# Second batch's norm on ScalarE with its projections ahead of the scores, causal masks in row halves, four slots of probabilities, and a new order of work

### Which function is being tuned?

```python
xn = _layernorm(x)                                  # (2, 1024, 256)
q, k, v = xn @ wq, xn @ wk, xn @ wv                 # 16 query heads, 4 key heads of 16
q, k = apply_rope(q), apply_rope(k)
attn = softmax(where(causal, -inf, q @ k.T / sqrt(16)))
attn_out = (attn @ v) @ wo
scores = xn @ router_w.T                            # 8 experts, the best 2 of them
routed = (silu(xn @ w1[e]) * (xn @ w3[e])) @ w2[e]  # 64 wide each, weighted and summed
return x + attn_out + sum(routed)
```

### Which lines change?

- **Norm of the second batch.** VectorE keeps the statistics of the first batch (four n for eight) and its first four norms. For the second batch ScalarE makes the statistics (N, "spread"): one activation with a sum for the negative mean, one square with a sum. GpSimd makes 1/deviation and the shift for all eight tiles at once (R, "deviations"). ScalarE makes twelve norms (z of tiles 4 to 15) as `scale * x + shift`.
- **Turned tiles.** The bf16 copy moves from GpSimd to ScalarE, which reads PSUM twice.
- **Projections of the second batch** (J, "projected"): the product goes to a bank of the other three, ScalarE copies 320 columns to a new tile `PJ` and takes values and router scores out; the rotation (q, "rotated") is done by GpSimd from `PJ`, four operations, some time later. In TensorE's string 15 of 16 x and 7 of 8 J stand ahead of the first s, and 20 m where 14 stood.
- **Masks.** `HIDE` has 64 columns, `SHOW_TO` two unit matrices for 64 rows each, built by GpSimd in the upper 64 partitions and copied by a DMA of SP to the lower 64. A diagonal step has four products of 64 rows and 256 columns in place of two of 128 rows and 512.
- **Slots.** `RING` is 4.
- **Weights.** The largest absolute weight takes one reduction in place of two and a third operation.
- **Order.** All five strings are new. SP's begins with eight k in place of six.

```diff
-RING = 3
+RING = 4
...
-FILLED_S = dict(turned=1, scores=1, flat=1)
+FILLED_S = dict(turned=1, projected=1, scores=1, flat=1)
...
-    ("DVE", "z"): range(QT),
-    ("POOL", "z"): range(QT, TILES),
+    ("ACT", "z"): range(CQ, TILES),
...
+            sp.wait_ge(ruled, 7)
+            sp.dma_start(MASKS[ROWS:P], MASKS[0:ROWS]).then_inc(halved, 16)
...
+                elif kind == "deviations":
+                    pool.wait_ge(squares, QT)
+                    g.tensor_scalar(SQUARES[:], SQUARES[:], 1.0 / D, LN_EPS, ALU.mult, ALU.add).then_inc(ve2, 1)
+                    pool.wait_ge(ve2, 1)
+                    g.tensor_tensor(RSTD[:, QT:TILES], SQUARES[:], NHALF[:], ALU.pow).then_inc(spread, 1)
+                    pool.wait_ge(spread, 1)
+                    g.tensor_tensor(SHIFT[:, QT:TILES], LESS[:], RSTD[:, QT:TILES], ALU.mult).then_inc(shift2, 1)
+                elif kind == "rotated":
+                    pool.wait_ge(v_spread, n + 1)
...
+                    g.tensor_tensor(rc, pj, cos, ALU.mult)
+                    g.tensor_tensor(rr[:, :, 0:half], pj[:, :, half:HD], sin[:, :, 0:half], ALU.mult)
+                    g.tensor_tensor(rr[:, :, half:HD], pj[:, :, 0:half], sin[:, :, half:HD], ALU.mult).then_inc(crossed, 1)
+                    pool.wait_ge(crossed, n - QT + 1)
+                    g.tensor_tensor(QK[:, n % 2], RC[:, n % 2], RR[:, n % 2], ALU.add).then_inc(turned_on, 1)
...
+                    a.copy(XT[:, n % 2], turned).then_inc(xt_sb, 1)
+                    a.copy(XNB[:, :, n * P:(n + 1) * P], turned).then_inc(xb_sb, 1)
+                elif kind == "spread":
...
+                    a.activation(SPARE[:], X[:, QT + n, :], ACT.Copy, scale=-1.0 / D, accum_out=LESS[:, n:n + 1]).then_inc(less, 1)
+                    act.wait_ge(less, n + 1)
+                    a.activation(SPARE[:], X[:, QT + n, :], ACT.Square, bias=LESS[:, n:n + 1], accum_out=SQUARES[:, n:n + 1]
+                                 ).then_inc(squares, 1)
+                elif kind == "norm":
...
+                    a.activation(XN[:, n % 4], X[:, n, :], ACT.Identity, bias=SHIFT[:, n:n + 1], scale=RSTD[:, n:n + 1]
+                                 ).then_inc(xn[1], 1)
...
+                        act.wait_ge(pk_ps, n + 1)
+                        a.copy(PJ[:, n], bank(step)[:, 0:QK_COLS])
...
-                        if diagonal:
-                            hide = HIDE[:].unsqueeze(1).broadcast_to([P, CQ, P])
-                            t_.matmul(bank(step, h), IDB[:], hide, start=True, stop=False, skip_group_check=True)
+                    if diagonal:
...
+                        for half in range(2):
+                            for h in range(PILE):
+                                rows = slice(ROWS * h, ROWS * (h + 1))
+                                keys = bank(step, h).rearrange("p (s a k) -> p s a k", s=CQ, a=2)[:, :, half, :]
+                                t_.matmul(keys, SHOW_TO[half][rows], HIDE[rows].unsqueeze(1).broadcast_to([ROWS, CQ, ROWS]),
+                                          start=half == 0, stop=False, skip_group_check=True)
```

### What does the profiler show before the change?

How to read it: one execution, slowest core, us unless ns; L and a number is a source line. 1 busy time by engine, 2 the same in 40 slices (tenths; PEclk the granted TensorE clock), 3 DMA queues, 4 the chain that set the end, 5 groups by cost and what they waited for, 6 DMA issues and landing times.

```text
span 305.1 us, 6697 instructions
## 1 busy us (share of the span) xinstructions
PE 273.7 (90%) x2234; PEld 111.3 (36%) x2243; DVE 241.2 (79%) x362; ACT 225.6 (74%) x450; POOL 126.2 (41%) x253
## 2 busy tenths in 40 slices
PE   0757578989999999999998999999999999999996
PEld 0434223333433243243432334346423364233245
DVE  2698987999899999998868898997698977632242
ACT  1143224789699889999889889974799778999950
POOL 7379461434746464240663273443302512312510
PEclk9999955999999999999999999999999999999999
DMA  7446416010001205201426800141120230310213
GB/s 247 132 91 117 87 38 121 20 22 17 4 0 23 52 12 112 52 4 18 88 52 107 226 21 2 36 37 34 20 70 2 52 54 2 98 26 2 66 41 103
DMA packets 49024, 17.60 MB, mean 58 GB/s; under 512 B 43104, under 2 KB 48480, under 8 KB 48992
## 3 DMA queue, kind: packets, MB, share of 16 engines
q1 hardware_dynamic: 48304, 16.39, 25.2%
q10 hardware_dynamic: 688, 0.79, 0.8%
HBM read 4.46 MB, written 2.10 MB: 22 GB/s over the span
## 4 chain that ended last, share of the span: by engine, by line
PE 74%; DVE 8%; ACT 5%; issue 4%; DMA 4%; POOL 2%; SPq 2%; ACTq 0%; DVEq 0%; POOLq 0%
PE ps L740 20%; PE ps L722 14%; PE ps L707 12%; PE ps L687 7%; DVE PM L597 6%; PE ps L700 5%; PE ps L780 5%; PE ps L759 4%; ACT PR L480 4%; PE ps L749 3%; PE ps L778 3%; DMA X<-x 2%; DMA STACKS<-MIXED 2%; PE ps L767 1%; PE ps L678 1%
## 5 line engine op out<-in xcount | busy, mean ns | idle before, releaser
L480 ACT ACTIVATE PR<-ps,SCALE 128x512 f32<-128x512 f32 (+1 forms) x320 | 184.6, 651 | 32.2 <-PE ps L722 29.6
L597 DVE TENSOR_REDUCE PM<-ps 128x8 f32<-128x1024 f32 x144 | 168.7, 1219 | 11.3 <-PE ps L707 10.0
L418 POOL TENSOR_SCALAR_AFFINE_SELECT PR<-PR 128x512 f32<-128x512 f32 x64 | 39.9, 637 | 96.6 <-ACT PR L480 96.6
L740 PE MATMUL ps<-PR,VA 128*32 128x512 f32 (+3 forms) x768 | 78.1, 496 | 0.1
L722 PE MATMUL ps<-STACKS 64*128 64x512 f16 (+3 forms) x384 | 73.9, 333 | 2.5 <-DMA STACKS<-MT 0.8
L707 PE MATMUL ps<-STACKS 64*128 64x128 f16 (+2 forms) x640 | 61.5, 274 | 7.2 <-DVE PM L597 5.7
L707 PEld LDWEIGHTS ps<-STACKS 64*128 64x128 f16 x640 | 24.2, 97 | 58.7 <-issue 55.2
L722 PEld LDWEIGHTS ps<-STACKS 64*128 64x128 f16 x384 | 23.9, 95 | 53.4 <-ACT PR L480 41.0
L740 PEld LDWEIGHTS ps<-PR,VA 128*32 128x32 f32 x768 | 16.9, 108 | 26.7 <-issue 20.6
L687 PE MATMUL ps<-WP,XT 128*128 128x392 f32 x64 | 25.0, 522 | 1.6 <-ACT XT L451 1.6
L433 POOL TENSOR_TENSOR HB<-MIXED,GATE 128x512 bf16<-128x512 f32 x16 | 16.5, 1044 | 18.9 <-DVE MIXED L650 17.3
(11 more groups left out here) (82 smaller groups left out, 219.7 us busy)
## 6 DMA issues: line engine op xcount, KB each, us to landing
X<-x SPq DMA_DIRECT2D x8, 256.0 KB, 6.3
out<-X SPq DMA_DIRECT2D x16, 128.0 KB, 1.8
MIXED<-w SPq DMA_DIRECT2D x3, 512.0 KB, 3.7
STACKS<-MT SPq DMA_DIRECT2D x64, 2.0 KB
WP<-w_proj ACTq DMA_DIRECT2D x1, 392.0 KB, 4.3
WO<-wo ACTq DMA_DIRECT2D x1, 256.0 KB, 6.0
STACKS<-MIXED SPq DMA_TRANSPOSE x16, 3.8
MT<-MPW SPq DMA_TRANSPOSE x16, 2.4
```

Source lines behind the costliest of these rows:

```text
L418: mask = g.affine_select(out=blk, in_=blk, compare_op=ALU.is_ge, fill=0.0, base=0, pattern=[[0, GRP], [1, P]], channel_multiplier=-1)
L480: a.activation(PR[:, k % RING, j, 0:width], bank(step)[:, 0:width], ACT.Exp, scale=SCALE[:]).then_inc(s_exp, 1)
L597: v_.tensor_reduce(spots, two_banks(step).rearrange("p h (a s n) -> p h a s n", a=2, n=P), AX.X, ALU.max).then_inc(m_max, 1)
L740: mm = t_.matmul(o_bank[VW * j:VW * (j + 1), CHUNK - width:CHUNK], VA[:, b * KVH + grp, kb, :], PR[:, n % RING, j, at:at + width], start=i ...
```

### How fast was the old version?

| | |
|---|---|
| median of three runs | 308.0 us (307.36 to 308.73) |
| profiled execution | 307.04 us, span 305.1 us |
| TensorE busy | 273.7 us |
| VectorE busy | 241.2 us |
| ScalarE busy | 225.6 us |
| GpSimd busy | 126.2 us |
| mean granted clock of TensorE | 0.972 of full speed |

### What was predicted before the run?

It took TensorE's work as the path after 48 us, behind a chain ending in VectorE's maxima. First exponential 55.0 + 122 + 115.2 = 292.2 us of span, 294.1 with 1.9 around it, stated as 295; range 284 to 306.

### Faster or slower?

Faster: a run takes 4.8% less time than it did.

The changed kernel takes 293.7 us (293.28 to 294.16) against 308.37 us for the kernel before on the same chip: ratio 0.9521, 95% interval 0.9478 to 0.9564, so 14.7 us off. The forecast was 295 us. The profiled execution took 293.48 us with a span of 291.6; the forecast span was 292.2.

What follows compares the result with a forecast made beforehand.

Steps and rivals of the forecast that it cites:

- Stage B: From the first score to the 192nd of 320 exponentials: 139.5 us before, forecast 122 with ScalarE held at 94%.
- the stall: ScalarE idle 1.3 us for scores while three second-batch stacks occupy SP; the new order was to save 1.3 us.
- Rival 1: TensorE's saving comes through whole: Stage B at 117.6 less 2.8 us of clock, total 288 us; chance 0.20.
- The front: Everything ahead of the first exponential, which was forecast at 55.0 us, 6.3 later than before.
- (a): TensorE's order: 20 maxima steps instead of 14 ahead of the first score, 1.15 us each; first exponential at 55.0 us.
- (b): ScalarE's order: 45.1 us of work ahead of its first exponential, which comes at 54.6 us if never idle.
- (c): SP's order: first turn of row maxima behind eight stacks instead of six, at 45.0 us; first exponential at 54.9.
- Stage C: From the 192nd exponential to the end: 117.6 us before, 2.4 less by diagonal steps and maxima, so 115.2.
- Masks: Diagonal steps' masks at 0.22 us instead of 0.52: 6.2 us off Stage B, and part of 2.4 off Stage C.
- Rival 2: GpSimd's rotations hold back masks, 3.6 us each where uncovered; priced at 302 us, chance 0.13.
- Rival 3: The mask halves don't pair on TensorE: 5.3 us more, total 300 us; chance 0.06.
- rival 4: The front is a relay, not throughput: first exponential at 74 us, total 314; decided from 68 us; chance 0.11.

Runs made afterwards that it cites:

- b_halves: The kernel before with only the masks of the diagonal maxima steps in row halves: 302.75 us, ratio 0.9823.
- b_halfj: The kernel before with one of the two products of each second-batch projection left out: 303.18 us, ratio 0.9827.
- a_halfj: The changed kernel with one of the two products of each second-batch projection left out: 291.14 us, ratio 0.9439 to the kernel before.
- a_norm: The changed kernel with the norms of tiles 4 to 7 back on VectorE: 294.08 us, ratio 0.9532 to the kernel before.
- a_sp: The changed kernel with SP's first turn of row maxima behind six stacks instead of eight: 294.35 us, ratio 0.9531 to the kernel before.
- a_full: The changed kernel with the old masks, two products of 128 rows and 512 columns: 299.97 us, ratio 0.9722 to the kernel before.
- b_ring4: The kernel before with four slots of probabilities instead of three and nothing else: 308.4 us, ratio 1.0001.
- b_dve: The kernel before with 36 more reductions of 256 columns on VectorE, one ahead of every fourth maxima reduction: 315.01 us, ratio 1.0225.

### Why the forecast held, point by point

**Stage B: 121.5 measured, 122 forecast.** The sum had TensorE losing 20.6 us and the stall of the earlier trace rows, for a path of 117.6. TensorE's busy time fell by 19.6, from 134.8 to 115.2; but some 2.7 of that, an estimate, is the clock (half of the 5.46 us busy at 0.50 in before), which the sum had left in, so the work itself gave nearer 17. The choice that weighed most was that ScalarE would be the next engine and could be held at 94%: demand 115.1, so 122. It was ScalarE: busy 117.1 of 121.5, 96%, and both sides were off by 2, the demand too low and the share too low. What happened is best seen in the exponentials of the stage, before and then after (busy us, mean ns, idle before and who ended it):

```profile
L480 ACT ACTIVATE PR<-ps,SCALE 128x512 f32<-128x512 f32 x151 | 93.9, 694 | 20.2 <-PE ps L722 18.9 <-PE ps L740 0.5
L480 ACT ACTIVATE PR<-ps,SCALE 128x256 f32<-128x256 f32 x40 | 16.7, 486 | 1.8 <-PE ps L722 1.7
```

```profile
L543 ACT ACTIVATE PR<-ps,SCALE 128x512 f32<-128x512 f32 x152 | 93.5, 707 | 2.9 <-PE ps L790 2.0
L543 ACT ACTIVATE PR<-ps,SCALE 128x256 f32<-128x256 f32 x40 | 16.8, 496 | 0.7 <-PE ps L790 0.6
```

ScalarE waited 22.0 us ahead of its exponentials, 6.7 of them ahead of the first and 15.3 within the stage; after, 3.6. Little is left to gain in this stage by taking work from TensorE alone: ScalarE has 4.4 us of idle time there (121.5 - 117.1).

What the 18.3 us are made of is shown in part: 2.6 by the masks (`b_halves`), 3.1 by half of the projections (`b_halfj`), and the clock's 2.7, an estimate. No run tells VectorE's share from that of the new order.

**Rival 1 was half there.** I left the loss of clock of stage B in the forecast. It went: the granted clock from 40 to 50 us, before and then after, with TensorE's busy time as the first pair of numbers:

```profile
40.00:50.00 10.00, 7.16 (x53) 2.58 (x54) 9.24 (x10) 2.81 (x7) 4.23 (x11) 0.50 0.21 41
```

```profile
40.00:50.00 10.00, 9.69 (x77) 5.02 (x77) 8.29 (x10) 6.64 (x24) 6.90 (x15) 0.97 0.58 127
```

Before, TensorE stood waiting for reductions and began its scores at 1.2 GHz; after, projections keep it busy for 9.7 of 10 us and it begins them at 2.4. That is rival 1's 2.8 us (2.7 by the stretch at 0.50 shown above), and not its 117.6.

**The front: 56.7 measured, 55.0 forecast.** The three reasons were meant to agree, and each gave its number by another way than I said.

- (a) put six more reductions in a row ahead of the first score. They don't run in a row: TensorE's projections and turned tiles stand between them, and VectorE waited 1.22, 0.93, 0.49 and 0.50 us for TensorE (its rows in after stand below). The step that failed is that I counted this work as covered by the reductions. It missed by more than the 1.7 us of the total: the first reduction came at 29.85, 1.5 sooner than the 31.3 that I took, and from there to the first exponential it was 26.9 us for my 23.7. `a_halfj`, with half of the projections' time gone and 23.9, shows that my chain would then have been nearly right.

```profile
38.24 2.35 DVE L657 TENSOR_REDUCE PM<-ps 128x8 f32<-128x1024 f32 x2 [1.22 <-PE ps L775]
41.52 1.22 DVE L657 TENSOR_REDUCE PM<-ps 128x8 f32<-128x1024 f32 x1 [0.93 <-PE ps L775]
...
43.37 5.99 DVE L657 TENSOR_REDUCE PM<-ps 128x8 f32<-128x1024 f32 x5 [0.49 <-PE ps L775]
...
52.61 3.49 DVE L657 TENSOR_REDUCE PM<-ps 128x8 f32<-128x1024 f32 x3 [0.50 <-PE ps L775]
```

- (b) took 0.485 for an activation of ScalarE without a row. After has the rows (busy us, mean ns, idle before):

```profile
L506 ACT ACTIVATE MIXED<-X,SHIFT,RSTD 128x256 f32<-128x256 f32 x12 | 6.7, 601 | 0.9 <-POOL SHIFT L398 0.7
L497 ACT ACTIVATE SPARE<-X,LESS 128x256 f32<-128x256 f32 x8 | 4.1, 508 | 0.3
L495 ACT ACTIVATE SPARE<-X 128x256 f32<-128x256 f32 x8 | 3.5, 432 | 0.3
L495 ACT ACTIVATION_READ_ACCUMULATOR SPARE<-X 128x1 f32 x8 | 1.6, 203 | 0.0
L497 ACT ACTIVATION_READ_ACCUMULATOR SPARE<-X,LESS 128x1 f32 x8 | 1.5, 186 | 0.0
```

  A norm is 0.601, and a statistic is four instructions, 1.33 us for my 0.97: 1.4 us and 2.9 us more than in the sum, the norm inside my bounds, the statistic outside them. Statistics well over 0.485 were one of my signs of being wrong. It came true and moved little: ScalarE is busy only 18.4 of 26.45 us in that stretch, and with four norms fewer (`a_norm`) the time is the same. The Trainium skill, "ScalarE: Activation LUTs", What ACT_TABLE_LOAD costs, gives 186 ns + 0.833 ns a column and 93 ns for each operand that is a column of its own; for a norm with two that comes to 585 ns, an estimate, and the row's 601 bears it out. It was the better price of the two.
- (c) had the eighth split end at 42.5 and the turn at 45.0; they came at 44.0 and 47.8. `a_sp` shows that it doesn't set the first exponential.

**Stage C: 3.2 us shorter, forecast 2.4.** The forecast was for the diagonal steps and maxima that leave it. Of the 1.8 us between 115.2 and 113.4, 1.0 is the cut (117.6 from 187.5, 116.6 from the exponential itself), and 0.8 I have no row for.

**Masks.** In TensorE's time the term was right (0.22 for four). In the kernel's time it was 5.4 us on before and 6.2 on after, where the sum had 6.2 for stage B and 2.0 for stage C, a step fewer in each included. A part did not come through: in `a_full` TensorE's 4.2 us more in stage B lengthen it by 2.0.

**The stall and the slot.** The idle 1.3 us ahead of an exponential is gone: no wait of ScalarE for a score in stage B is over 0.3 us. I gave the slot 0.5 us at most by itself and it gave nothing (`b_ring4`).

**Rival 2 fell.** A rotation on GpSimd costs 0.864 + 0.526 + 0.523 + 0.862 = 2.78 us (I had 2.6), and GpSimd's masks still wait for ScalarE, less long than in the earlier trace rows:

```profile
POOL PR L453 <- ACT PR L543: 81.1, 30, 11.6
```

No wait of TensorE for a mask shows. **Rival 3** fell with the 0.22 us, and **rival 4**, a first exponential from 68 us on, with 56.7.

So the total came out within 1.3 us by three misses of 0.5 to 1.8 us in the stages, two for and one against; that they nearly cancel is luck, and so is the early first reduction that hid half of the front's miss. The mechanism of stage B, ScalarE next behind TensorE, was the one put down; that of the front only in part.

### What carries over to other kernels?

Where three engines stand at 96, 90 and 87% of a stage, price the edit by what the second and third allow, and check it with a dummy load on each: an engine whose 6 us of extra work lengthen the stage by 3.3 to 5 is close to the path, one that gives 1 to 2.5 has slack. Hold the granted clocks of the two traces against each other before the difference is read. Work that is to fill a front should be put where it also keeps TensorE fed up to the first score: the granted clock there was 1.00 after and 0.50 before, worth some 2.7 us of stage B, an estimate that no run tests alone. And the slots of a buffer and the order of the queue that uses them are one thing: the fourth slot alone gave nothing, and with an order that did not fit it cost 8%.

### What did the runs show of the hardware that was not expected?

- A sum beside an activation is an instruction of its own on ScalarE: 203 and 186 ns, for one column, behind activations of 432 and 508.
- A step of fp32 projection (128 rows, 392 columns, four products) took 1.51 us at the full clock. The one that began at 38.62 took 2.53: 2.01 of them at half clock and 0.52 at full, which comes to 1.5 at the full clock, an estimate. Its two pieces (the clock is the number after the engines):

```profile
38.62:40.63 2.01, 2.01 (x4) 1.11 (x4) 1.97 (x2) 0.00 (x0) 0.00 (x0) 0.50 1.07 239
40.63:41.15 0.52, 0.52 (x4) 0.07 (x4) 0.00 (x0) 0.00 (x0) 0.00 (x0) 1.00 1.26 288
```

- VectorE at 90% of a stage was not slack: in `b_dve` 6.7 us more of work there cost 3.9.
